# Order of first-period set-up work and of on-chip key copies in a fused two-layer cross-attention kernel

**Profiler page.** One profiled execution on the slowest core, in us unless ns is written; L12 is line 12 of the kernel. 1 busy time (PEld: TensorE's weight loads), 2 busy tenths in 40 slices (PEclk: granted clock), 3 DMA queues, 4 the chain that ended last, 5 costly groups with the idle time before them and its releaser, 6 DMA issues.

```text
span 888.4 us, 21171 instructions
## 1 busy us (share of the span) xinstructions
PE 846.9 (95%) x7230; PEld 771.3 (87%) x7230; DVE 714.1 (80%) x1640; ACT 551.2 (62%) x1228; POOL 607.8 (68%) x949
## 2 busy tenths in 40 slices
PE   5859999999999999999999999999999999998985
PEld 3548999999999999999999999999999999998885
DVE  4667888888888888888888888888888888887765
ACT  3526666676666666666666676666667666665541
POOL 9234477677677776776777667776776776776765
PEclk9879999999999999999999999999999999999998
DMA  7333344332334433233444322334433133443001
GB/s 215 58 54 65 73 84 85 67 72 60 62 76 85 84 72 78 65 64 60 84 85 84 72 70 61 62 74 84 84 73 79 54 75 59 83 84 68 10 6 36
DMA packets 57680, 63.64 MB, mean 72 GB/s; under 512 B 8035, under 2 KB 45029, under 8 KB 57574
## 3 DMA queue, kind: packets, MB, share of 16 engines
q1 hardware_dynamic: 56870, 61.51, 33.2%
q10 hardware_dynamic: 704, 0.79, 0.7%
HBM read 15.87 MB, written 8.39 MB: 27 GB/s over the span
## 4 chain that ended last, share of the span: by engine, by line
PE 90%; DVE 4%; issue 2%; ACT 2%; POOL 1%; DMA 1%; SPq 0%; POOLq 0%; DVEq 0%; ACTq 0%
PE X L529 19%; PE X L439 19%; PE X L327 17%; PE S L545 7%; PE X L561 6%; PE S L455 6%; PE S L327 5%; PE X L369 4%; PE S L369 2%; PE X L385 1%; PE X L467 1%; POOL a_lo L1270 0%; PE S L352 0%; DMA cnT<-in_L_xattn_bq_dram 0%; POOL x_bo L1299 0%
## 5 line engine op out<-in xcount | busy, mean ns | idle before, releaser
L1270 POOL TENSOR_TENSOR a_lo<-act_f,a_hi 128x512 fp32r<-128x512 f32 x124 | 159.4, 1296 | 82.2 <-ACT a_hi L695 82.2
L828 ACT ACTIVATE probs_all<-S 120x512 f32<-120x512 f32 x256 | 137.9, 599 | 29.9 <-PE S L545 29.9
L439 PE MATMUL X<-hT_lo,w_hi 128*128 128x256 f32 x512 | 150.7, 294 | 1.4 <-DVE S L974 1.4
L529 PE MATMUL X<-w_lo,a_hi 128*128 128x256 f32 x512 | 145.5, 284 | 2.2 <-POOL a_lo L1270 1.5
L939 DVE TENSOR_REDUCE neg_max<-S 128x8 f32<-128x960 f32 x128 | 141.3, 1146 | 6.3 <-PE S L455 4.7
L439 PE MATMUL X<-hT_hi,w_lo 128*128 128x256 f32 x512 | 142.8, 279 | 0.0
L529 PE MATMUL X<-w_hi,a_hi 128*128 128x256 f32 x512 | 142.8, 279 | 0.0
L439 PE MATMUL X<-hT_hi,w_hi 128*128 128x256 f32 x512 | 142.8, 279 | 0.0
L529 PE MATMUL X<-w_hi,a_lo 128*128 128x256 f32 x512 | 142.8, 279 | 0.0
L701 ACT ACTIVATE late<-X 128x512 f32<-128x512 f32 x128 | 75.8, 592 | 99.8 <-PE X L439 99.8
L947 DVE SCALAR_TENSOR_TENSOR act_f<-late,X 128x512 f32<-128x512 f32 x128 | 87.2, 682 | 31.8 <-ACT late L701 30.2
(11 more groups left out here) (167 smaller groups left out, 2383.4 us busy)
## 6 DMA issues: line engine op xcount, KB each, us to landing
q_stack<-q_hi SPq DMA_DIRECT2D x62, 256.0 KB, 5.7
xs<-in_x_dram SPq DMA_DIRECT2D x32, 256.0 KB, 3.0
q_stack<-q_lo SPq DMA_DIRECT2D x31, 256.0 KB, 6.9
out_dram<-x_tiles SPq DMA_DIRECT2D x31, 256.0 KB, 2.1
k_stack<-k_hi SPq DMA_DIRECT2D x128, 60.0 KB, 2.6
cs<-in_ctx_dram SPq DMA_DIRECT2D x32, 120.0 KB, 2.2
k_stack<-k_lo SPq DMA_DIRECT2D x64, 60.0 KB, 2.5
act_f<-in_L_xattn_W_dram SPq DMA_DIRECT2D x1, 1024.0 KB, 7.6
```

The source lines that it names most:

```text
L439: last = nc.tensor.matmul(o, (w1_hi, w1_lo)[s][:, c, m * P:(m + 1) * P], (hT_hi, hT_lo)[v][:, c], start=(n == 0), stop=(n == len(parts) - 1))
L529: last = nc.tensor.matmul(X[:, 0, t * D:(t + 1) * D], (a_hi, a_lo)[s][:, u, lo:lo + P], (w2_hi, w2_lo)[v][:, 2 * u + i], start=(u == 0 and ...
L828: nc.scalar.activation(probs[:, 2 * p:2 * p + 2], S[0:LK, p % 4].rearrange("k (h q) -> k h q", h=2), ACT.Exp).then_inc(probs_set, 1)
L1270: G.tensor_tensor(a_lo[:, u], act_f[:, u], a_hi[:, u].bitcast(F32), ALU.subtract).then_inc(a_split, 1)
```

**Starting point.**

| | before |
|---|---|
| time, median of 3 runs | 889.17 us (888.6 to 890.84) |
| the profiled execution's own time | 890.26 us |
| span of the profiled execution | 888.4 us |
| mean granted TensorE clock | 0.987 |
| busy: TensorE, its weight loads, VectorE, ScalarE, GpSimd | 95%, 87%, 80%, 62%, 68% |

**Task.**

```python
qn = layer_norm(x) * g + b
q, k, v = qn @ Wq + bq, ctx @ Wk + bk, ctx @ Wv + bv      # 16 heads of 16
att = softmax(q @ k.T / 4) @ v
x = x + att @ Wo + bo
h = layer_norm(x) * g2 + b2_
x = x + silu(h @ W1 + b1) @ W2 + b2                        # hidden width 1024
# second layer: linear attention with elu feature maps, query x, key and value ctx
KV = elu(ctx).T @ ctx
Z = 1 / (elu(x) @ elu(ctx).sum(0) + 1e-6)
out = layer_norm(x + (elu(x) @ KV) * Z) * gamma + beta
```

**Change tried.** On SyncE, the bias row `bq` is issued before Wk and Wv, the small vectors before Wo and W1, and x and context of batch 1 after W1. In every period the six key copies are issued before the two copies of the maxima; before, they came after them and after the loads of the next context and x. The spreading of two columns over 128 columns (`spread_dense`) goes from VectorE in period 0, after the keys' low part, to ScalarE, after `wq_hi`; VectorE keeps the small `dense_tilt`. ScalarE copies the high part of W1 after the maxima's high part. VectorE makes the low parts of W1 and W2 at the end of their periods, and the context's low part ahead of the attention rows where no batch `d` exists.

```diff
--- before.py
+++ after.py
@@ -246,17 +246,17 @@
             load_c(Batch(0, 0))
             load_columns(3, ln_q_g, gain_loaded)
             load_columns(4, ln_q_b, gain_loaded)
+            sp.dma_start(bq_row, bq.rearrange("(a d) -> a d", a=1)).then_inc(bq_loaded, 16)
             load_weight(wqkvo_in[:, 1], Wk, wkv_loaded)
             load_weight(wqkvo_in[:, 2], Wv, wkv_loaded)
-            sp.dma_start(bq_row, bq.rearrange("(a d) -> a d", a=1)).then_inc(bq_loaded, 16)
-            load_x(Batch(0, 1))
-            load_c(Batch(0, 1))
-            load_weight(wqkvo_in[:, 3], Wo, wo_w1_loaded)
-            load_weight(w1_in, W1, wo_w1_loaded)
             for i, v in ((2, bv), (5, ln_ff_g), (6, ln_ff_b)):
                 load_columns(i, v, dense_small_loaded)
             sp.dma_start(b1_row, b1.rearrange("(a d) -> a d", a=1)).then_inc(b1_loaded, 16)
             sp.dma_start(bo_row, bo.rearrange("(a d) -> a d", a=1)).then_inc(dense_small_loaded, 16)
+            load_weight(wqkvo_in[:, 3], Wo, wo_w1_loaded)
+            load_weight(w1_in, W1, wo_w1_loaded)
+            load_x(Batch(0, 1))
+            load_c(Batch(0, 1))
             load_weight(w2_in, W2, w2_loaded)
             for dst, v in ((b2_all, b2), (gamma_all, gamma), (beta_all, beta)):
                 sp.dma_start(dst[:], v.rearrange("(a d) -> a d", a=1).to_broadcast([P, D])).then_inc(rows_loaded, 16)
@@ -296,6 +296,8 @@
                                          ).then_inc(k_stacked, 16)
 
                 new = g is not None and not (isinstance(g.half, int) and g.half == 0)
+                if f is not None:
+                    copy_keys()
                 if a is not None:
 
                     for ready, part, src in ((maxT_hid, 0, maxT_hi), (maxT_split, 1, maxT_lo)):
@@ -305,10 +307,8 @@
                 if new:
                     load_c(g)
                     load_x(g)
-                if f is not None:
-                    copy_keys()
-                    if not is_first(f):
-                        copy_queries()
+                if f is not None and not is_first(f):
+                    copy_queries()
                 if e is not None:
                     store(e)
 
@@ -669,6 +669,16 @@
             def columns_hi(dst, bank):
                 return nc.scalar.copy(dst[:], X[:, bank].rearrange("p (k q) -> p k q", k=KD))
 
+            def spread_dense():
+                act.wait_ge(dense_small_loaded, DENSE_SMALL_COUNT)
+                act.wait_ge(ones_set, 1)
+                for k in range(KD):
+                    nc.scalar.activation(bv_wide[:, k], ones[:, 0:P], ACT.Identity, scale=cols[:, 2, k:k + 1])
+                act.wait_ge(ff_tilt_set, 2)
+                for k in range(KD):
+                    last = nc.scalar.activation(ff_tilt_wide[:, k], ones[:, 0:P], ACT.Identity, scale=tilt[:, 1, k:k + 1])
+                last.then_inc(dense_spread, 1)
+
             def wo_high():
                 act.wait_ge(wo_w1_loaded, 16 * 2)
                 nc.scalar.copy(wo_hi[:], wqkvo_in[:, 3]).then_inc(dense_hid, 1)
@@ -746,6 +756,7 @@
                         x_high()
                         act.wait_ge(wq_set, 1)
                         nc.scalar.copy(wq_hi[:], wq_raw[:]).then_inc(wq_hid, 1)
+                        spread_dense()
                     act.wait_ge(kv_rows_ps, done(f))
                     wait(act, k_ps, number(f))
                     nc.scalar.copy(k_rows[:], X[0:LK, 3, 0:D]).then_inc(k_copied, 1)
@@ -773,7 +784,6 @@
                     normalise_x()
                 if a is not None and is_first(a):
                     w2_high()
-                    w1_high()
                 if not is_last(d):
                     gate(1)
                 hidden_hi(0)
@@ -791,6 +801,8 @@
                     act.wait_ge(maxT_ps, done(a))
                     wait(act, max_stacked, 16 * 2 * number(a))
                     nc.scalar.copy(maxT_hi[:], S[0:H * QT, 0, 0:P]).then_inc(maxT_hid, 1)
+                    if is_first(a):
+                        w1_high()
                 if b is not None:
                     act.wait_ge(shift2, done(b))
                     wait(act, hT_ps, number(b))
@@ -874,15 +886,11 @@
                 dve.wait_ge(wq_hid, 1)
                 V.tensor_tensor(wq_lo[:], wq_raw[:], wq_hi[:].bitcast(F32), ALU.subtract).then_inc(wq_split, 1)
 
-            def spread_dense():
+            def dense_tilt():
                 dve.wait_ge(dense_small_loaded, DENSE_SMALL_COUNT)
                 V.tensor_tensor(tilt[:, 1], cols[:, 6], cols[:, 5], ALU.subtract).then_inc(ff_tilt_set, 1)
-                for k in range(KD):
-                    V.tensor_scalar(bv_wide[:, k], ones[:, 0:P], cols[:, 2, k:k + 1], None, ALU.mult)
                 dve.wait_ge(ff_tilt_set, 1)
-                for k in range(KD):
-                    last = V.tensor_scalar(ff_tilt_wide[:, k], ones[:, 0:P], tilt[:, 1, k:k + 1], 1.0 / D, ALU.mult, ALU.mult)
-                last.then_inc(dense_spread, 1)
+                V.tensor_scalar(tilt[:, 1], tilt[:, 1], 1.0 / D, None, ALU.mult).then_inc(ff_tilt_set, 1)
 
             def wo_low():
                 dve.wait_ge(dense_hid, 1)
@@ -1067,16 +1075,23 @@
                     dve.wait_ge(xT_hid, done(f))
                     lo_part(xT_lo[:], bank(1), xT_hi[:]).then_inc(xT_split, 1)
 
+                def context_low():
+                    dve.wait_ge(cT_hid, done(f))
+                    lo_part(cT_lo[:], X[:, 0, 0:KD * LK].rearrange("p (k q) -> p k q", k=KD), cT_hi[:]).then_inc(cT_split, 1)
+
+                if f is not None and d is None:
+                    context_low()
                 if e is not None:
                     elu_x2(e, b)
                 elif b is not None:
                     attention_rows(b, 0)
                     attention_rows(b, 1)
                 if f is not None:
-                    dve.wait_ge(cT_hid, done(f))
-                    lo_part(cT_lo[:], X[:, 0, 0:KD * LK].rearrange("p (k q) -> p k q", k=KD), cT_hi[:]).then_inc(cT_split, 1)
+                    if d is not None:
+                        context_low()
                     if is_first(f):
                         set_up_query()
+                        dense_tilt()
                         x_low()
                         query_low()
                     if a is not None and is_first(a):
@@ -1091,8 +1106,6 @@
                     lo_part(qpT_lo[:], bank(1), qpT_hi[:]).then_inc(qpT_split, 1)
                 if b is not None:
                     attention_out(b)
-                    if is_first(b):
-                        w2_low()
                 if is_last(d):
                     hidden(d, 2)
                     last_hidden_lo(d, 0)
@@ -1117,8 +1130,6 @@
                                                       scalar=cols[:, 1, c:c + 1], in1=k_hi[:, c].bitcast(F32), op0=ALU.add,
                                                       op1=ALU.subtract)
                     last.then_inc(k_split, 1)
-                    if is_first(f):
-                        spread_dense()
                 if b is not None:
                     dve.wait_ge(wo_ps, done(b))
                     dve.wait_ge(x_bo_set, done(b))
@@ -1143,7 +1154,6 @@
                     lo_part(maxT_lo[:], S[0:H * QT, 0, 0:P], maxT_hi[:]).then_inc(maxT_split, 1)
                 if a is not None and is_first(a):
                     dense_rows()
-                    w1_low()
                 if a is not None:
                     dve.wait_ge(c_exped, done(a))
                     V.scalar_tensor_tensor(out=k_phi[:], in0=k_phi[:], scalar=-1.0, in1=cs[:, a.slot], op0=ALU.add,
@@ -1162,10 +1172,14 @@
                     lo_part(q_lo[:], bank(1), q_hi[:]).then_inc(q_split, 1)
                     if is_first(f):
                         wo_low()
+                if a is not None and is_first(a):
+                    w1_low()
                 if b is not None:
                     dve.wait_ge(kv_hid, done(b, KD))
                     for c in range(KD):
                         lo_part(kv_lo[:, b.slot, c], X[:, 2 + c, 0:KVW], kv_hi[:, b.slot, c]).then_inc(kv_split, 1)
+                    if is_first(b):
+                        w2_low()
                 if a is not None:
                     dve.wait_ge(k_phi_set, done(a))
                     wait(dve, kv_ps, KD * number(a))
```

**Forecast.** The prediction took TensorE to bound the full pipeline, so only its idle time in the first three periods could be won: 1.2 + 2.2 + 3.8 = 7.2 us, giving 882.0 us, range 878.5 to 885.5.

**After the run.** About level: a run takes 0.3% less time than it did.

| | before | after |
|---|---|---|
| median of 20 runs each | 890.25 us (888.6 to 892.97) | 887.54 us (885.75 to 890.58) |
| ratio of times, 95% interval | | 0.997 (0.9961 to 0.998) |
| the profiled execution's own time | 890.26 us | 885.75 us |
| span of the profiled execution | 888.4 us | 884.0 us |

The change is faster by 2.7 us, 0.3%, against 7.2 us forecast. The profiled execution of the changed kernel is the fastest of its 20, so its trace shows 4.4 us of span where the medians differ by 2.7; the difference between those two numbers is one of the things to explain.

The account below looks back on a forecast made before the run.

Parts of the forecast that it names:

- the bias row: At the start, TensorE waits 2.6 us for it; issuing it earlier gives about 1.2 us, as columns are ready at 7.06 us.
- the fold of W1: TensorE waits 2.2 us there for VectorE's spreads; with these on ScalarE earlier in period 0, the whole 2.2 us is won.
- the query copies' wait: Before the first scores of period 2, 4.1 us; with six key issues moved ahead, queries leave at about 42 us, winning 3.8.
- The six key issues ahead of the maxima's copies: They hold up the maxima's copies about as much as W1's high part stops holding up the second query projection; counted nothing.
- the low parts of W1 and W2 "land in slack": Low parts of W1 and W2, made later on VectorE, fall in slack; no time was counted for them.
- The clock: The granted clock may move the forecast sum by some microseconds either way.
- The way to a slower end: Full pipeline: key issues delay the maxima 0.62 us in each of 30 periods, about 900.5 us; chance of slower 0.03.

**Why the prediction was wrong in size.**

**The direction was right, the sum was not.** The forecast added 1.2 us for the bias row, 2.2 us for the fold of W1 and 3.8 us for the query copies' wait: 7.2 us, 882.0 us in all. Measured were 2.7 us (medians 890.25 and 887.54, ratio 0.997). The main cause: what the set-up changes win in period 0 is taken back by two sets of copies that TensorE has to wait for before period 1 ends (2.0 us for those of batch 0's keys, 2.8 us for those of the maxima), so only about one wait is removed, and either half of the change removes most of it. With the key copies' move alone the ratio was 0.9976, with the set-up changes alone 0.9967, with both 0.997.

**The bias row and the fold of W1** were sized about right. The first folding matmuls start at 6.73 us instead of 8.46, the fold of W1 at 16.27 instead of 20.16: 3.9 us ahead, where 3.4 were counted (3.0 against another execution with the old set-up, which reached the fold at 19.27). The step that failed is the next one, that this lead would reach the end: 1.4 us of it are left at the first scores of period 1, none at its transposed scores. The first scores of period 1 need not only the tilted W1 (ready at 25.74 us) but also the copies of batch 0's keys and queries, and these landed at 28.3 us. Before, tilted W1 was ready at 29.70 and hid that. Holding 1 MB of other loads back left the landing where it was (first scores at 28.89 us, ratio 0.9982); leaving out 255 KB of the copies brought the first scores to 26.30 us. It is the copies' own volume: 1,128 KB, most of which ran at about 120 GB/s with the DMA engines full.

**The six key issues ahead of the maxima's copies** were seen, and counted as a draw with ScalarE's later copy of W1's high part. They did cancel that, but nothing of the lead of 1.4 us came past this point: the maxima's copies leave SyncE at 36.90 us, as before (36.64), and the transposed scores start at 39.93 against 39.97. With the key copies put back behind the maxima's, the maxima's leave at 36.20 us and the transposed scores start at 39.23, so the order of issue is worth 0.7 us of this. Part of the rest went to TensorE's clock: from 28 to 32 us it was granted 0.50 of its full speed, against 1.00 before, the first eight matmuls of the scores took 2.04 us against 1.16, and the high part of the maxima is made only 0.6 us earlier than before (35.78 us against 36.36). A new wait in the middle of a chain is not a term of the sum; it is a point at which every lead won ahead of it is cut.

**The query copies' wait of 4.1 us** goes, as forecast: the queries leave at 39.32 us instead of 45.98. But TensorE reaches those scores later than before by other work, so they start 2.0 us earlier, not 3.8: the key and value projection ran at half clock, 2.90 us against 1.67, and it starts at 48.74 us against 47.64.

**The context's low part ahead of the attention rows** had no term in the sum, and seems to have a cost. VectorE now sits idle for the context's high part before it turns to the attention rows, and the projection waits for these rows. Below, the low part and the projection in the changed kernel, then the projection in the kernel in which only the key copies moved:

```profile
46.95 0.41 DVE L934 TENSOR_TENSOR cT_lo<-X,cT_hi 128x240 fp32r<-128x240 f32 x1 [2.52 <-ACT cT_hi L735]
...
48.74 0.75 PE L327 MATMUL X<-wkv_lo,cT_hi 128*120 128x512 f32 x1 [2.22 <-DVE S L982]
```

```profile
47.67 0.49 PE L327 MATMUL X<-wkv_lo,cT_hi 128*120 128x512 f32 x1 [0.89 <-DVE cT_lo L926]
```

The changed kernel begins this projection 2.6 us after the end of its attention matmuls of period 1, and so does the kernel with the set-up changes alone; where only the key copies moved it is 1.3 us (2.2 in the kernel before, where VectorE waited for the next x). No run put this one order back by itself, so its cost of about 1.3 us comes from comparing these kernels and isn't shown.

**That the low parts of W1 and W2 "land in slack"** missed an effect for the better. With W1's low part out of the way on VectorE, the instruction that frees the context's buffer starts at about 36.7 us instead of 39.90, and GpSimd's bias sum, which frees that of x, takes 1.5 us instead of 3.8. So the next context and x are loaded earlier (x at 38.46 us instead of 41.63 with the set-up changes alone), and the queries behind them leave earlier. That is why the set-up changes alone also remove most of the wait, and why the halves don't add.

**The clock** was left as a few microseconds either way. It is part of what separates executions: among the changed kernel's 20 runs, the three with a mean granted clock of 0.975 or 0.976 took 889.7 to 890.6 us, the seven at 0.986 or more 885.75 to 887.56. It isn't all of it: the seven at 0.982 lie between 885.82 and 889.28. With matmuls added in front of three waits it took 886.68 us, and its five runs spread by 1.0 us where the twenty spread by 4.8. The profiled execution (885.75 us) is a lucky one, which is why traces alone would put the gain at 4.4 us.

**The three limits lifted together:** with the third query copy shortened, the maxima's copies put first in period 1, and TensorE kept busy in two waits, all on top of the change, the kernel took 884.35 us, ratio 0.9928 (0.9914 to 0.9941): 6.4 us ahead of before. So those three together did limit the kernel. That this comes near the 7.2 us of the sum is in part chance: the kernel leaves out work (the 255 KB of that copy), so it isn't a better version, and neither the short copy nor the added matmuls were tried without the change, where they might bring something too. The way to a slower end, a maxima's copy delayed in every period, did not come: from 90 to 860 us TensorE is busy 762.63 us against 762.74.

**What to carry to other kernels.**

Before adding up waits that a change removes, follow the new start of each stage to the next point where several inputs meet, and ask of each other input when it arrives: an input that was early enough before becomes the floor, and the terms in front of it are worth only the distance to that floor. Price a copy between buffers on the chip by its volume at the rate this trace shows for such copies, not by the rate of loads. And where a fill phase has waits for TensorE, one profile isn't enough: compare medians, since the granted clock after each wait differs from run to run.

**What the runs showed of the hardware.**

Key and query copies from SBUF to SBUF, running together, moved a third of what loads did, with the DMA engines equally full. Windows of the changed kernel, first loads, mostly of weights, then these copies alone:

```profile
10.00:16.00 6.00, 5.54 (x24) 4.14 (x25) 3.56 (x10) 3.93 (x12) 5.77 (x8) 1.00 1.06 363
20.00:24.00 4.00, 3.11 (x10) 1.17 (x9) 2.65 (x7) 0.95 (x2) 3.64 (x6) 1.00 1.08 121
```

With all other loads held back, the same copies again moved 121 GB/s. It isn't so for every copy inside SBUF. A window of the kernel before, with key copies alone:

```profile
18.00:20.00 2.00, 0.00 (x0) 0.00 (x0) 2.00 (x5) 0.56 (x1) 1.94 (x4) 1.00 0.12 38
```

That is 38 GB/s at a share of 0.12, by estimate over 300 GB/s for full engines, so the low rate comes with the query copies (to 32 partitions each). Whether their narrow targets bring it, or something else, was not tried. The Trainium skill, page "DMA: Bandwidth & Descriptors", section "Why small descriptors are slow (HBM only)", says that transfers from SBUF to SBUF don't suffer from small descriptors as those of HBM do; no run here compares sizes of descriptors, so none shows whether that holds for these copies.

GpSimd's sums of two tiles slowed to less than half beside VectorE's subtraction of two SBUF tiles. GpSimd's bias sum in period 1, first the kernel before, where VectorE makes W1's low part from 37.63 to 39.97 us, then the changed one, where it does so only from 39.05 us on:

```profile
37.78 3.82 POOL L1299 TENSOR_TENSOR x_bo<-xs,bo_all 128x256 f32<-128x256 f32 x2 [10.23 <-DVE bo_all L911]
```

```profile
36.76 1.52 POOL L1313 TENSOR_TENSOR x_bo<-xs,bo_all 128x256 f32<-128x256 f32 x2 [10.91 <-DVE bo_all L919]
```

The Trainium skill, page "GPSIMD Engine Reference", section "1. Specifications", says that GpSimd shares its SBUF interfaces with VectorE and meets contention with VectorE instructions that have two SBUF inputs; this trace agrees, 3.82 us against 1.52. Of the 3.82 us the first of the two sums took 3.12, and the second, behind VectorE's work, 0.73. With only the key copies moved, where W1's low part still stands early, the two took 3.79 us; in the kernels built on the changed one 1.53 to 1.56.
